# Early query path, whole-height score matmuls, and moved weight copies in a four-layer kernel

### What is the reference?

```python
def _L0_xattn_ref(query, key_value, Wq, bq, Wk, bk, Wv, bv, Wo, bo):
    NUM_HEADS = 16
    ...
    attn = jnp.einsum('bhqd,bhkd->bhqk', q, k) * scale
    attn = jnp.clip(attn, -CLAMP, CLAMP)
    attn = jax.nn.softmax(attn, axis=-1)
    ...
    x = jnp.einsum('bhqk,bhkd->bqhd', attn, v).reshape(B, Nq, Cq)
    return x @ Wo + bo

def bitnet_linear(x, W, b):
    w_scale = jnp.maximum(jnp.mean(jnp.abs(W)), 1e-05)
    qW = jnp.sign(W) * (jnp.abs(W) > 0.5 * w_scale).astype(W.dtype)
    i_scale = jnp.maximum(jnp.max(jnp.abs(x)), 1e-08) / 127.0
    qx = jnp.clip(jnp.round(x / i_scale), -128.0, 127.0)
    out = jnp.einsum('...i,oi->...o', qx, qW) * (w_scale * i_scale)
    return out + b

# in reference(): _L0_ffn_ref is a SiLU-gated layer with 384 hidden features, _L1_xattn_ref is
# bitnet_linear projections, two single-head attention layers over the context and a bitnet
# feed-forward layer, _L1_ffn_ref is a mixture of 16 experts' q, k, v and output projections
# around a causal attention
x = x + _L0_xattn_ref(_layernorm(x), ctx_768, ...)
x = x + _L0_ffn_ref(_layernorm(x), w_gate, w_up, w_down)
x = x + _L1_xattn_ref(_layernorm(x), ctx_768, ...)
x = x + _L1_ffn_ref(_layernorm(x), sim_matrix, gates, q_proj, k_proj, v_proj, o_proj)
```

### What does the change do?

It has five parts. (1) At the start the layer-normed tokens are turned ahead of the key and value projections, VectorE copies both halves of them, the query projections follow each other, and the value copies come after the first query and key steps. (2) The score matmuls read all 128 rows of QS and KBD instead of 96, and all rows 96 to 127 of QS are cleared first. (3) GpSimd's third residual-plus-bias sum waits for x2 (the layer before is done) and not for qx3 (the quantised tokens). (4) ScalarE's copies weight_high(8) to (15) are spread over the third layer's steps. (5) More hold_clock matmuls: six instead of three ahead of the token projection, and three after each batch element's turns instead of three after both.

```diff
--- before.py
+++ after.py
@@ -417,7 +417,7 @@
             ln_batch(3, 1)
 
             pool.wait_ge(S("ld_bl"), 16 * 9)
-            pool.wait_ge(S("qx3"), B)
+            pool.wait_ge(S("x2"), B)
             pool.tensor_tensor(XB[:, :, :], X[:, :, :], rows_b[:, 2, :].unsqueeze(1).to_broadcast([R, NT, C]), ALU.add).then_inc(S("xb"), 1)
             for e in range(6, E):
                 weight_low(e)
@@ -498,17 +498,16 @@
                 act.wait_ge(S("q_stack"), NG * b + g + 1)
                 act.activation(QS[0:3 * KP, g, b * T:(b + 1) * T], bank(k, rows=3 * KP), ACT.Copy).then_inc(S("qs"), 1)
 
-            act.wait_ge(S("ln1_T"), 1)
-            act.activation(XNT[:, 0:T], bank(1), ACT.Copy).then_inc(S("ln1_XT"), 1)
             act.wait_ge(S("keys"), 1)
             act.activation(KTh[:, :, :], KTs[:, :, :], ACT.Copy).then_inc(S("k_hi"), 1)
-            for g in range(NG):
-                act.wait_ge(S("k_stack_ps"), g + 1)
-                act.activation(KS[0:3 * KP, g, :, :].rearrange("p b k -> p (b k)"), bank(g, NC, rows=3 * KP), ACT.Copy)\
-                    .then_inc(S("k_stack"), 1)
             for b in range(B):
                 act.wait_ge(S("q"), b + 1)
                 act.activation(QTh[:, b * T:(b + 1) * T], QT[:, b * T:(b + 1) * T], ACT.Copy).then_inc(S("q_hi"), 1)
+                if b == 0:
+                    for g in range(NG):
+                        act.wait_ge(S("k_stack_ps"), g + 1)
+                        act.activation(KS[0:3 * KP, g, :, :].rearrange("p b k -> p (b k)"), bank(g, NC, rows=3 * KP), ACT.Copy)\
+                            .then_inc(S("k_stack"), 1)
             for b in range(B):
                 for g in range(NG):
                     query_stack(b, g, stack_bank[g])
@@ -594,19 +593,21 @@
                     take_tokens(2, 1, 4)
                 weight_high(n)
             take_tokens(3, 0, 4)
-            for e in range(6, 14):
-                weight_high(e)
+            weight_high(6)
+            weight_high(7)
             take_tokens(3, 1, 5)
             act.wait_ge(S("wterT_ps"), 2)
             act.activation(WQT[5][:, :, :].rearrange("p k c -> p (k c)"), bview(0, FC * 2 * R, 0), ACT.Copy).then_inc(S("wterT"), 1)
             act.activation(WQT[6][:, :, :].rearrange("p k c -> p (k c)"), bview(1, FC * R, 0), ACT.Copy).then_inc(S("wterT"), 1)
-            weight_high(14)
-            weight_high(15)
+            weight_high(8)
+            weight_high(9)
 
             act.wait_ge(S("kk_ps"), 1)
             for l in range(2):
                 act.activation(KKm[l][:, :, :].rearrange("p b c -> p (b c)"), bank(6, B * R, 2 * l * R), ACT.Copy)
                 act.activation(KKt[l][:, :, :].rearrange("p b c -> p (b c)"), bank(7, B * R, 2 * l * R, KT), ACT.Copy).then_inc(S("kk"), 1)
+            weight_high(10)
+            weight_high(11)
 
 
             for l in range(2):
@@ -619,9 +620,11 @@
                         last = act.activation(P1[:, t, :], PS[:, 2 * b + i // 2, (i % 2) * NK:(i % 2 + 1) * NK], ACT.Exp, bias=nm1[:, t:t + 1],
                                               scale=SC1, accum_out=den1[:, t:t + 1])
                     last.then_inc(S("p1"), 1)
+                weight_high(12 + 2 * l)
                 for b in range(B):
                     act.wait_ge(S("p1_turned"), 2 * l + b + 1)
                     act.activation(PX1[:, b * T:(b + 1) * T], bank(6 + b, rows=KT), ACT.Copy).then_inc(S("p1_tail"), 1)
+                weight_high(13 + 2 * l)
             out_high(0)
             out_high(1)
 
@@ -723,6 +726,7 @@
                 turn(bank(0, KM, b * NK, CK), CM[:, b, :])
                 last = turn(bank(0, KT, b * NK + KM, CK), CT[:, b, :], KT)
             last.then_inc(S("ctxT_ps"), 1)
+            ln_turn(1, [1, 2])
             pe.wait_ge(S("ld_attn"), 16 * 6)
             pe.wait_ge(S("ctxT"), 3)
             pe.matmul(bank(3, NC), Wk_s[:, :], ctxT[:, :, :].rearrange("p b k -> p (b k)"), start=True, stop=True).then_inc(S("k_ps"), 1)
@@ -730,13 +734,10 @@
                 pe.matmul(bank(4, C, b * C), ctxT[:, b, 0:KM], Wv_s[:, :], start=True, stop=True)
                 last = pe.matmul(bank(5, C, b * C), ctxTail[:, b, :, :].rearrange("p j k -> p (j k)"), Wv_s[:, :], start=True, stop=True)
             last.then_inc(S("v_ps"), 1)
-            ln_turn(1, [1, 2])
-
-            def query_projection(b, done):
-                pe.wait_ge(done, 1)
+            for b in range(B):
+                pe.wait_ge(S("ln1_XT"), b + 1)
                 pe.matmul(bank(6 + b), Wq_s[:, :], XNT[:, b * T:(b + 1) * T], start=True, stop=True).then_inc(S("q_ps"), 1)
 
-            query_projection(0, S("ln1_XT"))
 
             def stack_rows(k, n, g, blocks, hi, lo):
 
@@ -751,11 +752,9 @@
 
             pe.wait_ge(S("stack"), 1)
             pe.wait_ge(S("k_lo"), 1)
-            pe.wait_ge(S("ln1_XTv"), 1)
             for g in range(NG):
                 stack_rows(g, NC, g, (0, 2), KTh[:, :, :].rearrange("p b k -> p (b k)"),
                            KTl[:, :, :].rearrange("p b k -> p (b k)")).then_inc(S("k_stack_ps"), 1)
-            query_projection(1, S("ln1_XTv"))
             pe.wait_ge(S("q"), B)
             for g in range(2):
                 stack_queries(0, g, stack_bank[g])
@@ -781,7 +780,7 @@
                     pe.wait_ge(S("rowmax"), n - 1)
                 q0 = b * T + i * R
                 for a in range(2):
-                    last = pe.matmul(bank(2 * (n % 2) + a, 2 * NK), QS[0:3 * KP, g, q0:q0 + R], KBD[0:3 * KP, b, g, 2 * a:2 * a + 2, :].rearrange("p h k -> p (h k)"), start=True, stop=True)
+                    last = pe.matmul(bank(2 * (n % 2) + a, 2 * NK), QS[:, g, q0:q0 + R], KBD[:, b, g, 2 * a:2 * a + 2, :].rearrange("p h k -> p (h k)"), start=True, stop=True)
                 last.then_inc(S("scores"), 1)
 
             def turn_maxima(k):
@@ -1027,7 +1026,7 @@
             ln_turn_batch(3, 1, 5)
             turn_weights_b()
             spread_rows(3)
-            hold_clock(3, 3)
+            hold_clock(3, 6)
             pe.wait_ge(S("ln3_XT"), 2)
             for b in range(B):
                 pe.matmul(bank(4 + b), WQT[2][:, :], unshift[:, :], start=True, stop=False)
@@ -1052,7 +1051,7 @@
                         turn(bank(4 + b, R, i * R), P1[:, t, 0:KM])
                         last = turn(bank(6 + b, R, i * R, KT), P1[:, t, KM:NK])
                     last.then_inc(S("p1_turned"), 1)
-                hold_clock(1, 3)
+                    hold_clock(1, 3)
                 for b in range(B):
                     pe.wait_ge(S("p1_main"), 2 * l + b + 1)
                     pe.wait_ge(S("p1_tail"), 2 * l + b + 1)
@@ -1204,7 +1203,8 @@
                 for j in range(HG):
                     v.memset(VT[j * KP:j * KP + KT, :, s::2, j * KP + s * DW + D], 1.0)
             v.memset(ctxTail[:, :, :, :], 0.0)
-            v.memset(KS[3 * KP:, :, :, :].bitcast(F32), -1.0).then_inc(S("last_rows"), 1)
+            v.memset(KS[3 * KP:, :, :, :].bitcast(F32), -1.0)
+            v.memset(QS[3 * KP:, :, :].bitcast(F32), 0.0).then_inc(S("last_rows"), 1)
             v.wait_ge(S("last_rows"), 1)
             for b in range(B):
                 v.wait_ge(S("ld_x"), 16 * B)
@@ -1214,13 +1214,15 @@
             v.tensor_copy(ctxT[:, :, :], cps).then_inc(S("ctxT"), 1)
             for b in range(B):
                 v.tensor_copy(ctxTail[:, b, :, 0:KT], cps[:, b, KM:NK].unsqueeze(1).to_broadcast([CK, HG, KT])).then_inc(S("ctxT"), 1)
-            for i in range(TB):
-                ln_norm(1, i)
+            for b in range(B):
+                for i in range(b * TB, (b + 1) * TB):
+                    ln_norm(1, i)
+            for b in range(B):
+                ln_out(1, b, 1 + b)
+
             v.wait_ge(S("ld_attn"), 16 * 6)
             v.wait_ge(S("k_ps"), 1)
             v.tensor_scalar(KTs[:, :, :].rearrange("p b k -> p (b k)"), bank(3, NC), cols[:, 1:2], None, ALU.add).then_inc(S("keys"), 1)
-            for i in range(TB, NT):
-                ln_norm(1, i)
             def query_projection(b):
                 v.wait_ge(S("q_ps"), b + 1)
                 v.tensor_scalar(QT[:, b * T:(b + 1) * T], bank(6 + b), cols[:, 0:1], SC0, ALU.add, ALU.mult).then_inc(S("q"), 1)
@@ -1241,10 +1243,14 @@
                 v.tensor_tensor(KBD[:, 0, g, :, :], KS[:, g, 0, :].unsqueeze(1).to_broadcast([R, HG, NK]).bitcast(F32),
                                 headmask[:, :].unsqueeze(2).to_broadcast([R, HG, NK]), ALU.mult).then_inc(S("kbd"), 1)
 
+            query_projection(0)
             v.wait_ge(S("k_hi"), 1)
             v.tensor_tensor(KTl[:, :, :], KTs[:, :, :], KTh[:, :, :].bitcast(F32), ALU.subtract).then_inc(S("k_lo"), 1)
-            v.wait_ge(S("ln1_T"), 2)
-            v.tensor_copy(XNT[:, T:2 * T], bank(2)).then_inc(S("ln1_XTv"), 1)
+            query_projection(1)
+            query_low(0)
+            v.wait_ge(S("consts"), 3)
+            spread_keys(0)
+
             v.wait_ge(S("v_ps"), 1)
             for s in range(2):
```

(7 more changed lines are left out.)

### What does the profiler show before the change?

One profiled execution on the slowest core, in us unless ns is written; L12 is line 12 of the kernel. 1 busy time (PEld: TensorE's weight loads), 2 busy tenths in 40 slices (PEclk: granted clock), 3 DMA queues, 4 the chain that ended last, 5 costly groups with the idle time before them and its releaser, 6 DMA issues.

```text
span 305.8 us, 4134 instructions
## 1 busy us (share of the span) xinstructions
PE 251.3 (82%) x1250; PEld 176.4 (58%) x1250; DVE 224.6 (73%) x593; ACT 153.8 (50%) x390; POOL 162.6 (53%) x205
## 2 busy tenths in 40 slices
PE   1649799989869758779887997699999999979981
PEld 0526565555434527566445775486787868757750
DVE  7595677798536799684569878558667776878796
ACT  4125576556653323851528215265656565665761
POOL 5561078744674241493303454676667666663773
PEclk9995699999998999999999979899999999997997
DMA  6599100000000000000000000000000000000000
GB/s 197 107 291 290 29 4 0 0 2 0 1 0 2 0 0 0 2 1 1 2 0 0 2 0 2 0 0 1 0 2 2 0 0 3 0 0 17 20 17 18
DMA packets 16183, 7.76 MB, mean 25 GB/s; under 512 B 3041, under 2 KB 16033, under 8 KB 16161
## 3 DMA queue, kind: packets, MB, share of 16 engines
q1 hardware_dynamic: 14737, 6.40, 8.4%
q10 hardware_dynamic: 1424, 1.10, 1.2%
HBM read 6.97 MB, written 0.52 MB: 25 GB/s over the span
## 4 chain that ended last, share of the span: by engine, by line
PE 45%; DVE 32%; POOL 9%; ACT 6%; issue 4%; DMA 2%; SPq 1%; DVEq 0%; POOLq 0%; ACTq 0%
PE PS L1128 6%; PE PS L1129 6%; PE PS L1130 6%; PE PS L705 4%; POOL PT L396 4%; DVE ACO L1595 4%; PE PS L831 2%; PE PS L784 2%; POOL ACP L453 2%; PE PS L1153 2%; PE PS L817 2%; DVE ACD L1592 2%; DVE hmx L1517 2%; DMA rows_b<-in_L_xattn_bv 2%; DVE mx L1281 2%
## 5 line engine op out<-in xcount | busy, mean ns | idle before, releaser
L453 POOL TENSOR_TENSOR ACP<-ACP,YS 128x384 f32<-128x384 f32 x48 | 48.5, 1011 | 17.2 <-ACT YS L671 14.7
L671 ACT ACTIVATE YS<-PS,RW 128x384 f32<-128x384 f32 (+2 forms) x96 | 39.9, 472 | 29.9 <-PE PS L1130 24.8
L1592 DVE SCALAR_TENSOR_TENSOR ACD<-PS,RW,ACD 128x128 f32<-128x128 f32 (+2 forms) x88 | 41.4, 471 | 9.3 <-PE PS L1130 6.8
L1128 PE MATMUL PS<-WEh,XTh 128*128 128x512 f32 x96 | 42.7, 444 | 2.6 <-ACT YS L671 2.0
L396 POOL TENSOR_SCALAR PT<-PT 128x512 f32<-128x512 f32 x40 | 25.2, 630 | 28.8 <-ACT PT L540 26.8
L1129 PE MATMUL PS<-WEl,XTh 128*128 128x512 f32 x96 | 39.1, 408 | 0.0
L1130 PE MATMUL PS<-WEh,XTl 128*128 128x512 f32 x96 | 38.9, 406 | 0.0
L1281 DVE TENSOR_REDUCE mx<-PS 128x4 f32<-128x616 f32 x32 | 24.6, 793 | 11.3 <-PE PS L784 11.0
L540 ACT ACTIVATE PT<-PS 128x512 f32<-128x512 f32 x40 | 22.4, 597 | 10.2 <-PE PS L817 9.5
L1128 PEld LDWEIGHTS PS<-WEh,XTh 128*128 128x128 f32 x96 | 18.9, 197 | 7.1 <-ACT YS L671 2.4
L671 ACT ACTIVATE YS<-PS,RWO 128x128 f32<-128x128 f32 x64 | 18.3, 368 | 7.6 <-PE PS L1130 7.5
(11 more groups left out here) (292 smaller groups left out, 574.1 us busy)
## 6 DMA issues: line engine op xcount, KB each, us to landing
WE<-in_L_ffn_q_proj SPq DMA_DIRECT2D x4, 256.0 KB, 4.8
WE<-in_L_ffn_k_proj SPq DMA_DIRECT2D x4, 256.0 KB, 4.9
WE<-in_L_ffn_v_proj SPq DMA_DIRECT2D x4, 256.0 KB, 4.8
OE<-in_L_ffn_o_proj SPq DMA_DIRECT2D x4, 256.0 KB, 4.9
X<-in_x SPq DMA_DIRECT2D x2, 256.0 KB, 3.1
WL<-in_L_xattn_W_f ACTq DMA_DIRECT2D x1, 512.0 KB, 4.9
out<-X SPq DMA_DIRECT2D x8, 64.0 KB, 1.5
WL<-in_L_xattn_W_f ACTq DMA_DIRECT2D x1, 256.0 KB, 5.1
```

The source lines that it names most:

```text
L453: added = pool.tensor_tensor(acc, first, part(e), ALU.add)
L671: last = act.activation(YS[:, slot, base + off:base + off + z - a], bank(2 + n % RING, z - a, off), ACT.Copy, scale=w[:, t, e:e + 1])
L1128: pe.matmul(bank(k), xh, wh, start=True, stop=False)
L1592: ins = v.scalar_tensor_tensor(acc, src, w, acc, ALU.mult, ALU.add)
```

### What were the times without the change?

| | |
|---|---|
| median of 3 runs | 307.57 us (306.62 to 308.06) |
| the profiled execution's own time | 307.57 us |
| its span in the trace | 305.8 us |
| busy: PE / DVE / ACT / POOL | 251.3 / 224.6 / 153.8 / 162.6 us |
| TensorE's granted clock over the span | 0.95 |

### What was expected?

Where the change acts, chains of short dependent steps, not one full engine, hold the kernel. 307.6 - 2.2 + 0.7 - 1.1 + 0.5 = 305.5 us, shaded to 305.2 us for a higher clock; range 301.5 to 309.0 us.

### Did it help?

The edit cost 1.3% of the run time.

The changed kernel takes 312.38 us (310.2 to 316.54, four runs) where the kernel before takes 307.35 us (the median of four runs now, one more than above). The ratio is 1.0129, 95% interval [1.0081, 1.0177]: slower, 4.0 us by the ratio. The ratio leaves disturbed executions out and the median does not, so this text compares ratios. The profiled execution took 311.64 us, with a span of 309.9 us against 305.8 before, 4.1 us more.

What follows compares the result with a forecast made beforehand.

Steps and rivals of the forecast that it cites:

- The clearing costs 3.6 us on VectorE, straight ahead of the statistics.: At the start: clearing all of QS, 4096 values per partition, takes 3.6 us on VectorE ahead of the first statistics.
- The new order alone starts the query stacks 5 to 6 us earlier, so that in spite of the clearing they start near 22.5 us, and at the full clock 2.2 us remain as gain.: At the start: earlier queries offset the clearing; eight stacks at probably full clock save 2.2 us, at most 3.2 us.
- A higher clock between 31 and 45 us, 0.3 us.: Between 31 and 45 us: a higher clock, for which 305.5 us was shaded to 305.2 us.
- The sum beside the normalisation costs 0.7 us.: In the bitnet layer: GpSimd's residual sum (2.35 us) moves onto the normalisation at 123.06 us, slowing it by 0.7 us.
- the strongest way that I named: Clearing not made good at the start, clock low until 29 us, sum stopping normalisation fully: about 310 us; slower, chance 0.19.
- The spread copies free the multiplies, 1.1 us.: In the bitnet layer: spreading the weight copies frees the two multiplies of the first layer, about 1.1 us saved.
- The additional clock-holding matmuls cost 0.5 us.: On the path of each layer: three more clock-holding matmuls at 0.11 us each, 0.5 us in all with rounding.
- The scores' 32 more rows cost nothing.: In the score matmuls: reading 32 more rows was priced at zero.

### Why was the prediction wrong?

I had forecast 305.2 us, faster; the change made the kernel 1.3% slower, 312.38 us. **The main cause is the clearing of QS at the start**, which puts the first statistics of VectorE off by 4.27 us. Of the four parts that were taken back one at a time (the early queries were always kept) it is the only one whose removal alone brings the time back to that of before: ratio 1.0030 [0.9992, 1.0069] without it, 1.0129 [1.0081, 1.0177] with it. In three pairs of kernels that differ in it alone, with the scores' 32 more rows that need it, it cost 1.0, 1.2 and 1.4 points, 3.0 to 4.2 us; with intervals of 0.25 to 0.8 points to either side the three can't be told apart. The second cause lies in the third layer: the early residual sum on GpSimd and the additional clock-holding matmuls cost 1.0 point together, 3.1 us. Taking away only one of them gains nothing (1.0143 without the early sum, 1.0224 without the additional matmuls), and taking away both does (1.0027). With neither the clearing nor these two, the early queries and the spread weight copies alone made the kernel faster: 304.01 us, ratio 0.9889 [0.9809, 0.9969]. The account, taken in this order: -1.1 points for those, +1.4 for the clearing, +1.0 for the sum and the clock-holding matmuls, 1.3 in all.

The steps one by one:

- *The clearing costs 3.6 us on VectorE, straight ahead of the statistics.* Right in kind, 0.7 us too small: the statistics began 4.27 us later. I had scaled the clearing's own row of the smaller buffer (1.08 us) and left out the 0.29 us ahead of it; ahead of the large one it is 0.80 us.
- *The new order alone starts the query stacks 5 to 6 us earlier, so that in spite of the clearing they start near 22.5 us, and at the full clock 2.2 us remain as gain.* This is the step that failed. Without the clearing the first stack began at 19.59 us (19.23 us with the sum late too) instead of 22.87, 3.3 to 3.6 us earlier and not 5 to 6. With the clearing it began at 24.10 us, 1.2 us later than before. The clock was as forecast, 1.00 between 20 and 31 us and 0.69 before, but it gave back less: the eight stacks took 6.4 us from the first start to the last end instead of 7.7. And it did not reach the end of the stage: before, VectorE's maxima had waited for TensorE's scores; now the last scores waited 1.95 us for the maxima, which stood behind a key copy of 2.47 us beside GpSimd's first residual sum of 2.85 us. So the maxima of the first group were copied at 36.36 us instead of 35.15. Without the clearing they came at 31.84 us: new order and clock gained 3.3 us at this point, and the clearing cost 4.5.
- *A higher clock between 31 and 45 us, 0.3 us.* It did not come: 0.76 in that stretch in both traces.
- *The sum beside the normalisation costs 0.7 us.* The mechanism was right, the term too small by far: the four normalisations took 4.44 us instead of 1.12. TensorE's turns of them began at 127.17, 128.12 and 129.07 us, each just behind the end of one of GpSimd's instructions. I had scaled a doubling of one multiply, where the row would have allowed the whole length of the sum to be charged, as in the strongest way that I named. The sum's cost does not end there: TensorE idles for 3.04 us, the granted clock of the stretch falls to 0.67, and up to the first exponential pass 13.6 us instead of the 8.8 with the sum late. In the attention layers 2.5 us of that come back. On the kernel before this part alone cost 7.2 us.
- *The spread copies free the multiplies, 1.1 us.* The multiplies did fall from 1.62 to 0.80 us, but the spreading did not do it, so that this term came true was luck. With the copies spread and the sum late the first still took 1.62 us; with the sum early it took 0.80 us with or without the spreading, as GpSimd was done with its backlog of subtractions sooner. What the spreading did do, I had not seen: it keeps those subtractions out of the quantisation. That is worth 3.8 us when the sum is early (ratio 1.0252 with the copies in one block) and nothing when it is late.
- *The additional clock-holding matmuls cost 0.5 us.* Failed in size: with the sum late they cost 1.2 to 1.3 points, 3.6 to 4.0 us. Part of it is direct. In the kernels without clearing, 1.0 us is lost from the quantised tokens to the first exponential (5.37 against 4.40 us): the token projection comes 0.3 us later, and one tiny VectorE step (128 x 4) then falls beside a GpSimd subtraction and takes 0.9 us instead of 0.2. The rest shows as a lower clock later: 0.89 against 0.94 in the stretch up to the routing weights (0.5 us), and 0.92 against 1.00 in the stretch from there to the second tile of q, k, v (21.83 against 20.34 us). That the added matmuls cause the lower clock there is not shown.
- *The scores' 32 more rows cost nothing.* The traces agree: the first four score matmuls take 0.80 us with 128 rows and with 96, and from the first to the last copy of the maxima pass 43.8 to 44.1 us in four traces with 128 rows and 43.8 to 44.0 us in three with 96. No run has the 128 rows without the clearing or the other way round. Nothing was gained by them either.

As the strongest way to a slower kernel I had named three things together, at about 310 us: that the clearing is not made good, that the clock stays low until 29 us, and that the sum stops the normalisation for its full length. The first and the third came true, the second did not.

That GpSimd and VectorE get in each other's way fits what the Trainium skill says in GPSIMD Engine Reference, section "Key points": they share their SBUF interfaces, and contention arises with VectorE instructions in a two-port mode or with two SBUF inputs. The Trainium skill's VectorE: DVE Perf Modes, sections "The perf-mode tier table" and "What auto-detection actually checks", has a float32 tensor_scalar between SBUF tensors at twice the plain rate, in the mode that reads with both ports. The trace agrees on the three kinds compared: the normalisation, SBUF to SBUF with one input, took 4.44 us for 1.12; the multiply with two SBUF inputs 1.62 us for 0.80; the maxima read from PSUM took 0.80 us beside the subtractions and away from them.

Three things stay open. The first is how much of the start TensorE's clock decides. One trace of a kernel with this new order and without the clearing, of an execution of 313.09 us, has a clock of 0.76 between 20 and 31 us where the three others have 0.93 to 0.97; there the maxima were copied at 35.49 us and not at 31.4 to 31.8. So TensorE's speed does matter at the start, and at the full clock it is just no longer TensorE that finishes last.

The second is why the early sum and the additional clock-holding matmuls stand in for each other in full. Two pieces are seen: the early sum gives back 2.4 to 2.5 us in the attention layers, because the subtractions are done sooner; and among the kernels with the clearing the clock in the stretch behind the routing weights is 1.00 with both or with neither (19.99 and 19.98 us), but 0.92 with only one (21.25 and 21.48 us). The kernel before has neither of them, and 0.92 and 21.44 us there, so this is no rule of these two parts alone; one trace per kernel cannot tell a rule from chance.

The third is the changed kernel's last stretch, 1.3 us shorter than before, which no part of the change touches.

### What carries over to other kernels?

Before moving a GpSimd elementwise operation to an earlier time, look at which short VectorE steps it will run beside: each of them can wait for the rest of a GpSimd instruction, and what follows it in GpSimd's program moves too. Clearing a buffer ahead of the first step of the longest chain puts the whole chain off by the clearing's length, so look first for an engine that is idle then, or for a later place; neither was tried here, only leaving it out. Parts of one change can hide each other; taking them back one at a time showed one cost of two here, and only taking two back together showed the other.

### What was not expected of the hardware?

- The row of a clearing is not its whole cost. Clearing 4096 values has a row of 3.47 us, but in front of it VectorE stood for 0.80 us with no wait that explains it, in every trace of a kernel with the clearing, and the next step came 4.27 us later than without the clearing: 1.04 ns per value, where the row alone gives 0.85. In front of the clearings of 1024 values (0.91 us) and 1232 values (1.08 us) stand 0.28 and 0.29 us, for which the profile does name a wait. The gap is larger ahead of the larger clearing, so it may belong to it; no run tells.
- VectorE steps of a few values are held as well: a 128 x 1 product took 0.95 us beside a GpSimd subtraction of about 1 us, and 0.15 us alone. A reciprocal of 128 x 4 beside the same kind of subtraction was not held: 0.16 us, against 0.18 us away from it.
- Six clock-holding matmuls, which the profile counts as twelve, took 2.77 us in the changed kernel at the lower clock and 1.50 us with the sum late at the upper one: matmuls meant to keep the clock up cost nearly double where it has already fallen.
